# First attention of a fused two-layer network: three products of two-byte halves in place of one float32 product

## The diff under test

The tiles hT and cT, and the turned weights of K and V, hold two float16 halves in the place of one float32. ScalarE's copy out of PSUM writes the high half, and VectorE then subtracts it from the same PSUM bank to write the low half. Each of the products scores, V and K becomes three: high by high, low by high, high by low, summed in PSUM. Scores wait for the low halves, and turn_in waits for them before it overwrites the banks. The exponentials' transposes and the output stay float32. Four semaphores for constants are merged into one.

```diff
-        hT = by_slot(gu(2048, 1024), DC)
-        cT = [by_slot(gu(3072, 1024), DC), by_slot(gu(11264, 1024), DC)]
+        def in_halves(v):
+            return v.rearrange("p (s z c d) -> p s z c d", s=2, z=2, c=DC)
+
+        hT = in_halves(gu(2048, 1024, F16))
+        cT = [in_halves(gu(3072, 1024, F16)), in_halves(gu(11264, 1024, F16))]
+        WKV = {n: AT[:, n].rearrange("p c d -> p (c d)").bitcast(F16).rearrange("p (z c d) -> p z c d", z=2, c=DC) for n in (1, 2)}
...
+            def low_of(to, high, at, signal):
+                flat2 = lambda v: v.rearrange("p c d -> p (c d)")
+                dve.tensor_tensor(flat2(to), bank(at), flat2(high), ALU.subtract).then_inc(s_(signal), 1)
+
+            def lows_turned(b):
+                p = b % 2
+                dve.wait_ge(s_("ht_sb"), b + 1)
+                low_of(hT[:, p, 1], hT[:, p, 0], 4 * p, "turned_low")
+                dve.wait_ge(s_("ct_sb"), b + 1)
+                cT_ = cT[b // 2 % 2]
+                low_of(cT_[:, p, 1], cT_[:, p, 0], 4 * p + 1, "turned_low")
+
             stats_in(0)
             stats_in(1)
+            lows_turned(0)
+            lows_turned(1)
             dve.wait_ge(s_("mask_in"), 16)
...
                 if i == 0:
+                    dve.wait_ge(s_("attw_sb"), 1)
+                    low_of(WKV[2][:, 1], WKV[2][:, 0], 3, "attw_low")
+                    dve.wait_ge(s_("attw_sb"), 2)
+                    low_of(WKV[1][:, 1], WKV[1][:, 0], 7, "attw_low")
                     dve.wait_ge(s_("kv_bias_in"), 32)
...
                         batch_variance("l", 2 * i - 2 + p, p, shift=True)
+                if i < 3:
+                    for p in range(2):
+                        lows_turned(2 * i + 2 + p)
                 if i == 0:
                     stats_in(3)
...
-                cp(AT[:, n].rearrange("p c d -> p (c d)"), bank(at)).then_inc(s_("attw_sb"), 1)
+                to = WKV[n][:, 0] if n in (1, 2) else AT[:, n]
+                cp(to.rearrange("p c d -> p (c d)"), bank(at)).then_inc(s_("attw_sb"), 1)
...
-                cp(hT[:, p].rearrange("p c d -> p (c d)"), bank(4 * p)).then_inc(s_("ht_sb"), 1)
+                cp(hT[:, p, 0].rearrange("p c d -> p (c d)"), bank(4 * p)).then_inc(s_("ht_sb"), 1)
...
-                cp(cT[b // 2 % 2][:, p].rearrange("p c d -> p (c d)"), bank(4 * p + 1)).then_inc(s_("ct_sb"), 1)
+                cp(cT[b // 2 % 2][:, p, 0].rearrange("p c d -> p (c d)"), bank(4 * p + 1)).then_inc(s_("ct_sb"), 1)
...
                     if i > 0:
-                        pe.wait_ge(s_("ht_sb"), b - 1)
+                        pe.wait_ge(s_("turned_low"), 2 * b - 2)
...
-                    if i > 0:
-                        pe.wait_ge(s_("ct_sb"), b - 1)
...
+            def three_products(out_, left, right):
+                for e, (x, y) in enumerate(((0, 0), (1, 0), (0, 1))):
+                    for c in range(DC):
+                        last = mm(out_, left(x, c), right(y, c), start=(e == 0 and c == 0), stop=(e == 2 and c == DC - 1))
+                return last
...
-                    pe.wait_ge(s_("ht_sb"), b + 1)
-                    pe.wait_ge(s_("ct_sb"), b + 1)
+                    pe.wait_ge(s_("turned_low"), 2 * b + 2)
                     pe.wait_ge(s_("o_read"), b + 1)
                     for q in range(QT):
-                        for c in range(DC):
-                            last = mm(bank(4 * p + 2)[:, q * S:q * S + S], hT[:, p, c, q * P:q * P + P], cT_[:, p, c], start=(c == 0), stop=(c == DC - 1))
+                        last = three_products(bank(4 * p + 2)[:, q * S:q * S + S], lambda z, c: hT[:, p, z, c, q * P:q * P + P], lambda z, c: cT_[:, p, z, c])
...
                 if i == 0:
-                    pe.wait_ge(s_("attw_sb"), 2)
+                    pe.wait_ge(s_("attw_low"), 2)
...
                     for k in range(QT):
-                        for c in range(DC):
-                            last = mm(bank(4 * p + 3)[:, k * D:k * D + D], cT_[:, p, c, k * P:k * P + P], AT[:, 2, c], start=(c == 0), stop=(c == DC - 1))
+                        last = three_products(bank(4 * p + 3)[:, k * D:k * D + D], lambda z, c: cT_[:, p, z, c, k * P:k * P + P], lambda z, c: WKV[2][:, z, c])
...
                     for g in range(DC):
-                        for c in range(DC):
-                            last = mm(bank(4 * p + 3)[:, g * S:g * S + S], AT[:, 1, c, g * P:g * P + P], cT_[:, p, c], start=(c == 0), stop=(c == DC - 1))
+                        last = three_products(bank(4 * p + 3)[:, g * S:g * S + S], lambda z, c: WKV[1][:, z, c, g * P:g * P + P], lambda z, c: cT_[:, p, z, c])
```

More of the change, by code:

```diff
@@ L336, in _ @@
             pc.step(pool.memset(half[:, :], -0.5))
-            pool.sem_inc(s_("half_ready"), 1)
+            pool.sem_inc(s_("constants"), 1)
             pc.step(pool.memset(ident[:, :], 0.0))
@@ L340, in _ @@
                                        base=0, pattern=[[-1, P]], channel_multiplier=1))
-            pool.tensor_copy(ident16[:, :], ident[:, :]).then_inc(s_("ident"), 1)
-            pool.memset(ones[:, :], 1.0).then_inc(s_("ones"), 1)
+            pool.tensor_copy(ident16[:, :], ident[:, :]).then_inc(s_("constants"), 1)
+            pool.memset(ones[:, :], 1.0).then_inc(s_("constants"), 1)
             pc.step(pool.memset(sel[:, :], 0.0))
@@ L346, in _ @@
                                            base=base, pattern=[[-1, HEADS]], channel_multiplier=1))
-            pool.sem_inc(s_("sel_ready"), 1)
+            pool.sem_inc(s_("constants"), 1)
             def rsqrt(n, ts):
@@ L797, in place_sel @@
                 dve.tensor_copy(slot, sel[96:128].unsqueeze(2).broadcast_to([32, HEADS, S])).then_inc(s_("sel_placed"), 1)
-            dve.wait_ge(s_("sel_ready"), 1)
+            dve.wait_ge(s_("constants"), 4)
             place_sel(0)
@@ L996, in load_table @@
                 act.activation(sc[:, 60:61], half[:, 0:1], function)
-            act.wait_ge(s_("half_ready"), 1)
+            act.wait_ge(s_("constants"), 1)
             for n, (v, w) in enumerate(((g_x, 2), (g_f, 2), (clip_x, 1), (clip_d, 1))):
@@ L1273, in _ @@
             mm = pe.matmul
-            pe.wait_ge(s_("ident"), 1)
-            pe.wait_ge(s_("ones"), 1)
+            pe.wait_ge(s_("constants"), 3)
             def turn_attention(n, at):
```

## The computation

```
x = x + tanh(g_xattn[0]) * attention0(layernorm(x), ctx, mask)     # x, ctx: 8 x 256 x 256
x = x + tanh(g_ffn[0])   * ffn0(layernorm(x))                      # 4-bit weights, 16-bit activations
x = x + tanh(g_xattn[1]) * attention1(layernorm(x), ctx)           # 16 heads; K = ctx Wk^T + bk, V = ctx Wv^T + bv
x = x + tanh(g_ffn[1])   * ffn1(layernorm(x))                      # 8-bit weights and activations

attention0: scores = einsum('bqd,bkd->bqk', hidden, keys); where(mask == 0, -1e10, scores)
            softmax over k; einsum('bqk,bkd->bqd', weights, values)
```

## The kernel as it stood

| | |
|---|---|
| median of 3 runs | 514.14 us (513.82 to 516.22) |
| profiled execution, its own time | 516.18 us |
| its span | 514.2 us |
| TensorE matmul busy | 406.8 us, 79% |
| VectorE busy | 389.9 us, 76% |
| ScalarE busy | 319.4 us, 62% |
| GpSimd busy | 170.5 us, 33% |
| chain that ended last | TensorE 44%, VectorE 32%, issue 11%, ScalarE 8% |

### Its profile

One profiled execution on the slowest core, in us unless ns is written; L12 is line 12 of the kernel. 1 busy time (PEld: TensorE's weight loads), 2 busy tenths in 40 slices (PEclk: granted clock), 3 DMA queues, 4 the chain that ended last, 5 costly groups with the idle time before them and its releaser, 6 DMA issues.

```text
span 514.2 us, 8291 instructions
## 1 busy us (share of the span) xinstructions
PE 406.8 (79%) x2630; PEld 250.8 (49%) x2630; DVE 389.9 (76%) x765; ACT 319.4 (62%) x489; POOL 170.5 (33%) x149
## 2 busy tenths in 40 slices
PE   2999899399999299269797588999999986558564
PEld 1888788255443034157685134555555543222143
DVE  2689867656879979978986876789888824469984
ACT  3647488767378769573234167787777872359640
POOL 2010399120037875201941700011101000149836
PEclk9999999699999879779999669999999998679879
DMA  6930102240000000000342102102220000000013
GB/s 215 353 87 0 42 1 81 82 141 30 1 2 0 0 1 0 0 1 1 97 134 72 47 0 64 45 23 58 61 61 1 0 1 1 0 0 1 0 42 122
DMA packets 35070, 24.06 MB, mean 47 GB/s; under 512 B 3552, under 2 KB 34400, under 8 KB 34912
## 3 DMA queue, kind: packets, MB, share of 16 engines
q1 hardware_dynamic: 34464, 23.67, 15.4%
q10 hardware_dynamic: 576, 0.00, 0.1%
HBM read 17.37 MB, written 6.29 MB: 46 GB/s over the span
## 4 chain that ended last, share of the span: by engine, by line
PE 44%; DVE 32%; issue 11%; ACT 8%; POOL 2%; DMA 1%; DVEq 1%; POOLq 0%; SPq 0%; ACTq 0%
PE PS L1420 8%; PE PS L1543 5%; DVE GU L811 5%; PE PS L1513 5%; PE PS L1531 4%; PE PS L1564 3%; PE PS L1489 3%; PE PS L1288 3%; PE PS L1316 2%; PE PS L1334 2%; DVE gmx L694 2%; DVE gmx L704 2%; DVE GU L746 2%; DVE GU L699 2%; PE PS L1501 2%
## 5 line engine op out<-in xcount | busy, mean ns | idle before, releaser
L811 DVE TENSOR_REDUCE GU<-PS 128x2 f32<-128x512 f32 x128 | 82.4, 682 | 18.1 <-PE PS L1513 16.6
L1420 PE MATMUL PS<-KQ,W 128*128 128x512 f16 x396 | 91.3, 390 | 4.1 <-ACT GU L1156 2.3
L1216 ACT ACTIVATE GU<-PS 128x512 f32<-128x512 f32 x128 | 73.4, 597 | 24.3 <-PE PS L1531 22.7
L1420 PEld LDWEIGHTS PS<-KQ,W 128*128 128x128 f16 x396 | 38.8, 100 | 52.6 <-issue 5.3
L357 POOL TENSOR_TENSOR brstd<-bvare,half 128x2 f32<-128x2 f32 x16 | 14.1, 884 | 143.9 <-DVE bvare L866 110.1
L1513 PE MATMUL PS<-GU 96*128 96x512 f16 x128 | 50.2, 414 | 12.2 <-DVE GU L811 8.3
L992 ACT ACTIVATE GU<-PS 128x512 f32<-128x512 f32 (+1 forms) x64 | 40.0, 656 | 23.2 <-PE PS L1420 12.8
L1531 PE MATMUL PS<-GU 128*128 128x256 f16 x256 | 49.7, 279 | 1.6 <-ACT GU L1216 1.1
L418 POOL TENSOR_TENSOR GU<-GU 128x1024 int32<-128x1024 int32 x12 | 28.1, 2358 | 32.7 <-DVE GU L699 32.7
L1489 PE MATMUL PS<-W,GU 128*128 128x256 f16 x288 | 33.9, 280 | 4.6 <-DVEq L763 4.6
L464 POOL TENSOR_TENSOR GU<-GU 128x512 f32 x24 | 30.4, 1285 | 19.0 <-DVE GU L937 19.0
(11 more groups left out here) (207 smaller groups left out, 884.4 us busy)
## 6 DMA issues: line engine op xcount, KB each, us to landing
GU<-k_scratch SPq DMA_DIRECT2D x48, 64.0 KB, 2.5
GU<-q_scratch SPq DMA_DIRECT2D x24, 128.0 KB, 2.6
k_scratch<-KQ SPq DMA_DIRECT2D x4, 512.0 KB, 5.4
q_scratch<-KQ SPq DMA_DIRECT2D x32, 64.0 KB, 1.7
out<-H SPq DMA_DIRECT2D x16, 128.0 KB, 1.7
GU<-in_ctx SPq DMA_DIRECT2D x4, 256.0 KB, 3.8
GU<-in_mask_BxS_ik SPq DMA_DIRECT2D x1, 1024.0 KB, 9.5
ui<-in_ctx SPq DMA_DIRECT2D x4, 256.0 KB, 4.9
```

The costliest lines, as they stand in the source:

```text
L811: dve.tensor_reduce(NMX[:, c, 2 * u:2 * u + 2], bank(c).rearrange("p (e k) -> p e k", e=2), AX.X, ALU.max, negate=True).then_inc(s_("sm_fr ...
L1216: act.activation(PT[:, u, e].rearrange("p c q -> p (c q)"), bank(2 + e), ACT.Exp).then_inc(s_("pt_ready"), 1)
L1420: last = mm(out_, W0[:, n, wz, d * 768 + j * P:d * 768 + j * P + P], XT[xz][:, d, TW * c:TW * c + TW], start=(e == 0 and d == 0), stop=(e ...
```

## A guess before measuring

Up to about 95 us TensorE and VectorE were taken to set the pace in turns, GpSimd behind block_units. 514.1 plus 5.5 (later block_units) minus 0.5 (GpSimd's wait) gave 519.1; predicted 519.0 us, between 513.5 and 522.5.

## Timing with the edit

New time over old: 1.0167, so slower.

The changed kernel took 523.46 us (median of 4 runs, 523.02 to 523.84); the kernel before, run beside it, took 514.89 us (513.82 to 516.22). That is 1.0167 times as long, 95% interval 1.014 to 1.0194, or 8.6 us more. The forecast was 519.0, between 513.5 and 522.5. The two profiled executions took 523.84 and 516.18 us, with spans of 521.9 and 514.2 us. So the traces differ by 7.7 us only: the profiled execution of before took 1.3 us more than its median, that of the changed kernel 0.4. What follows splits those 7.7 us.

The account below looks back on a forecast made before the run.

Parts of the forecast that it names:

- TensorE's saving: Scores, V, K and four turns: twelve groups at about 2.65 us instead of 3.45 give TensorE back 9.6 us.
- TensorE's granted clock is 1.00 there: Where the change acts, up to about 95 us: TensorE was taken to run at full granted clock, 1.00.
- waits of VectorE for TensorE in turn 0, made shorter by the faster products, absorb about 4: Ahead of block_units: of 9.8 us of subtractions, shorter VectorE waits take up about 4, leaving block_units 5.5 to 6 later.
- From there GpSimd runs almost without a gap: Behind block_units: GpSimd works through the weights from 59.92 to 90.5 us; its last rsqrt waits only 0.58 us for VectorE.
- behind block_units GpSimd sets the pace: From block_units up to about 95 us: GpSimd, not TensorE or VectorE, was taken to set the pace.
- All that follows shifts: Behind GpSimd's last rsqrt: the last normalised rows, the maximum and everything after come about 5 us later.
- The rival of the prediction: VectorE subtracts in its waits, half of TensorE's 9.6 us stays on the path: 509.5 us; faster by over 0.5% got 0.12.

## Looking back

### Why the prediction was wrong: VectorE was seen, TensorE's clock was not

The change put 18 subtractions on VectorE (11.4 us busy) and made TensorE's score, V and K products faster. The prediction said slower, by 5 us; measured were 8.6 us (514.89 to 523.46).

**The main cause is the subtractions on VectorE.** With them taken out and the faster products kept, the kernel took 512.25 us; with the subtractions alone and the float32 products kept it took 527.88 us; the kernel before took 515.02 beside both. So the subtractions cost 11.2 us on top of the products and 12.9 us without them; the products bring 2.8 us alone and 4.4 beside the subtractions. Some of these amounts are the shifts of later stages (below): at the first gate product (the first product of the first feed-forward, where the first stage ends) the four kernels stand at 96.42 (no subtractions), 111.51 (subtractions alone), 106.64 (changed) and 100.43 us (before), so up to there the subtractions cost 10.2 and 11.1 us and the products bring 4.0 and 4.9. The prediction had this right in kind: VectorE's work stands ahead of what releases GpSimd's chain of weight preparation, and is worth more than TensorE's saving.

**TensorE's saving: right in size, and right in how much of it counts.** The prediction took 2.65 us for a group of 24 two-byte products in the place of 3.45 us for eight float32 ones. Measured were 2.62. Of the 9.6 us that twelve groups save, 4.0 to 4.9 us showed at the end of the first stage; the prediction had let about 4 count.

**The step that failed first: "TensorE's granted clock is 1.00 there".** This was true of the kernel before and was carried over to the changed one. The subtractions made TensorE wait 5.43 us ahead of the first V; behind that wait its granted clock was at the lower of its two levels (0.50, that is 1.2 instead of 2.4 GHz), and the group took 5.30 instead of 2.78 us. The float32 products with the same subtractions showed the same, 6.25 us for a group that takes 3.62 at full clock. With TensorE kept at work on constants in that wait, the group took 2.79 us, the first gate product came 2.54 us earlier, and the whole took 520.77 us (2.7 less; that the two are so near is in part chance, since later stages moved by up to 2.0 us both ways). The Trainium skill, page "TensorE: Matmul & The Clock Gate", section "What's actually happening", says that the slow clock is the state at rest and that activity lifts it; this trace agrees, by the granted clock of 0.50 in the first 3 us behind the wait, 0.74 over the stretch of turn 0 (1.00 before), and 1.00 in that stretch once the wait was filled.

The term that came out wrong by this is "waits of VectorE for TensorE in turn 0, made shorter by the faster products, absorb about 4". The prediction counted 14 subtractions of 0.7 us (0.68 measured), 9.8 us, ahead of block_units, VectorE's operation in turn 2 that releases GpSimd, and forecast it 5.5 to 6 us later. It came 7.5 us later, so the waits absorbed 2.3. In turn 0's stretch of 13.30 us VectorE was at work 8.06 us, no more than the 8.20 before, since it stood waiting for the slow V. With that wait of TensorE filled it was at work 10.69 us, block_units came 4.9 us late, and the waits absorbed 4.9: without the slow clock the forecast of 4 would have been some 1 us too low. The two errors partly cancel.

**"From there GpSimd runs almost without a gap": right, its recovery under-sized.** GpSimd's chain started 7.47 us later and ended 6.21 us later. Its two waits for VectorE, 1.1 us together, vanished where 0.5 us had been allowed. That "behind block_units GpSimd sets the pace" holds for the changed kernel; before, the chain that ended last ran from there over TensorE and VectorE and met GpSimd only at its last rsqrt, which waited 0.58 us for VectorE. The first stage came out 6.2 us longer, for a forecast of 5; with the wait filled, 3.7.

**"All that follows shifts": the second step that failed.** The stages behind were not changed, but did not just shift: the gate stage (from the first gate product to the first product of the second attention's query stage) gave 1.1 us back, the query stage took 54.83 us in the place of 52.84, the rest 0.6 more, 1.5 us in sum. The query stage's extra is TensorE's clock again: the same products ran at 0.91 of full clock on average, for 0.97 before. Of the gate stage's 1.1 us, 0.8 lie in its first 18 products, which took 4.58 us for 5.41. The kernel before, with nothing but a delay ahead of its first statistics that put the first gate product 1.7 us later, took 54.78 us for that stage and rose by 3.5 us in all; its three later parts differed by -1.0, +1.9 and +0.6 us from the kernel before, almost as in the changed kernel. So the moment at which the work arrives is enough to make all of this 1.5 us. In the kernels without the subtractions, with the subtractions alone and with the filled wait the query stage took 52.85, 52.94 and 53.04 us, so it hangs on no half of the change. These are lengths from one profiled execution of each kernel. The same page and section of the Trainium skill says that the window by which the clock is set is free-running and does not start anew with the kernel. That is in line with these runs, in which like waits (2.65 and 2.66 us) were followed by a slow group in one kernel and by a fast one in another; they do not test it.

The sum over the profiled executions is then 6.2 - 1.1 + 2.0 + 0.6 = 7.7 us. The remaining 0.9 us to the 8.6 of the medians is there because the profiled execution of before lay further above its median than that of the changed kernel. Left open are where the 0.6 us behind the query stage lie, and which moments of arrival give the query stage 52.9 us and which 54.8: a delay meant to try another one in the changed kernel was hidden in the waits for loads.

The rival of the prediction, that VectorE takes the subtractions in its waits and the time falls to 509.5 us, is out: even with no subtraction at all the kernel took 512.25 us, 2.8 less than before and not 4.8.

### What to carry to other kernels

Splitting a float32 product into three two-byte ones saves a quarter of TensorE's time here, but each operand costs the engine that makes its low half a whole pass over PSUM; count that pass against the engine that paces the stage, not against TensorE. When an edit opens a wait of several microseconds ahead of TensorE, price the first group behind the wait at half the clock as one end of the range, and don't take the clock of the profile before for the profile after. Here waits of 4.19 to 5.93 us were followed by slow groups; whether a shorter one was depended on more than its length. After a shift, expect unchanged stages to move by a microsecond or two either way with the clock's slow stretches: a delay alone cost the unchanged kernel 3.5 us where 1.7 had reached the gate stage.

### What the runs showed of the hardware

- Behind one wait of TensorE of 5.43 us the 24 products took 2.5 us more (5.30 for 2.78 us); behind a wait of 1.48 us the same group took 2.79 us. Behind waits of 4.71 and 4.19 us float32 groups took 6.25 and 6.28 us, for 3.62 to 3.69 without them.
- A like wait did not always have the like effect: eight float32 products of the query stage, behind a wait of 2.65 or 2.66 us that came ahead of four short products, took 1.89 us in the kernel before, 3.27 in the changed one and 3.35 in the kernel before with a delay.
- Products of constants that nobody reads were enough to hold the clock up in one wait: 18 of them (4.18 us) brought the end of the first stage 2.5 us forward.
- The length of an unchanged stage came in two sizes: the query stage took 52.84 to 53.04 us in four of the kernels and 54.78 to 54.98 in the other three, by one profiled execution of each. The runs of the changed kernel lie within 0.8 us of each other, those of the kernel before between 513.45 and 516.22 us.
